# The feed-forward block of a decoder's last stage with its hidden layer laid out by features

**Profile.** The page is one execution under the profiler, slowest core; times in us unless marked ns, Lnnn a source line. Parts: engine busy times, 40 slices in busy tenths (PEclk is TensorE's granted clock), DMA queues, the critical chain, the costliest instruction groups (busy, mean ns, idle before and its releaser), DMA issues.

```text
span 1008.4 us, 23413 instructions
## 1 busy us (share of the span) xinstructions
PE 887.2 (88%) x10199; PEld 613.2 (61%) x10199; DVE 586.3 (58%) x1284; ACT 399.8 (40%) x733; POOL 74.4 (7%) x155
## 2 busy tenths in 40 slices
PE   3999898999998986889879998799999989778995
PEld 2675645777776565358556665377777747543864
DVE  3687645666655265733768756466666444757246
ACT  2655136555650213042345532455555320411531
POOL 3021100000000010000112101000000001000011
PEclk9999999999999998579899999999999999975979
DMA  9000000000000000000010000000000000000000
GB/s 227 3 4 2 0 1 1 2 2 1 2 1 2 1 1 1 1 3 4 0 49 5 3 2 0 1 1 1 2 2 2 1 1 1 1 0 1 4 1 21
DMA packets 14554, 8.94 MB, mean 9 GB/s; under 512 B 5817, under 2 KB 13782, under 8 KB 14454
## 3 DMA queue, kind: packets, MB, share of 16 engines
q1 hardware_dynamic: 14006, 7.40, 2.9%
q10 hardware_dynamic: 256, 0.05, 0.0%
q0 software_dynamic: 192, 0.01, 0.0%
HBM read 6.41 MB, written 1.05 MB: 7 GB/s over the span
## 4 chain that ended last, share of the span: by engine, by line
PE 76%; DVE 14%; ACT 5%; issue 2%; POOL 1%; DMA 1%; SPq 0%; DVEq 0%; ACTq 0%
PE PS L526 62%; PE PS L748 10%; DVE mx L1629 3%; PE PS L612 2%; ACT arena_q L1252 2%; DVE bn L1390 1%; POOL rstd L458 1%; ACT arena_q L1097 1%; DVE mx L1452 1%; DVE arena_w L1457 1%; PE PS L547 1%; DMA arena_w<-in_table_sel 1%; ACT arena_w L1159 1%; ACT arena_q L1246 1%; PE PS L771 1%
## 5 line engine op out<-in xcount | busy, mean ns | idle before, releaser
L526 PE MATMUL PS<-arena_q 128*32 128x64 f32 (+7 forms) x3136 | 227.6, 362 | 17.7 <-ACT arena_q L1097 5.1
L526 PEld LDWEIGHTS PS<-arena_q 128*32 128x32 f32 (+3 forms) x3136 | 130.2, 153 | 78.0 <-DVE mx L1629 28.0
L1097 ACT ACTIVATE arena_w<-PS 128x512 f32<-128x512 f32 x180 | 108.1, 601 | 141.4 <-PE PS L748 117.9
L526 PE MATMUL PS<-arena_w,arena_q 128*64 128x128 f32 (+3 forms) x3200 | 156.7, 260 | 3.8 <-DVE arena_w L1524 1.7
L526 PEld LDWEIGHTS PS<-arena_w,arena_q 128*64 128x64 f32 (+3 forms) x3200 | 117.4, 123 | 48.5 <-issue 45.2
L1515 DVE TENSOR_REDUCE mx<-PS 128x2 f32<-128x1332 f32 x64 | 98.9, 1546 | 69.0 <-PE PS L526 69.0
L748 PE MATMUL PS<-table,arena_w 128*128 128x128 f32 (+1 forms) x768 | 112.8, 283 | 5.8 <-ACT arena_w L1097 5.8
L1200 ACT ACTIVATE arena_w<-PS,nb 128x666 f32<-128x666 f32 x128 | 104.1, 814 | 7.4 <-DVE nb L1517 3.9
L1097 ACT ACTIVATE arena_q<-PS 128x1024 f32<-128x1024 f32 (+6 forms) x68 | 48.9, 745 | 146.4 <-PE PS L526 131.8
L748 PEld LDWEIGHTS PS<-table,arena_w 128*128 128x128 f32 (+1 forms) x768 | 82.0, 142 | 29.6 <-issue 16.1
L1097 ACT ACTIVATE xT<-PS 128x512 f32<-128x512 f32 x20 | 12.0, 598 | 127.0 <-PE PS L547 116.2
(11 more groups left out here) (251 smaller groups left out, 1204.2 us busy)
## 6 DMA issues: line engine op xcount, KB each, us to landing
x_tm<-in_x SPq DMA_DIRECT2D x4, 256.0 KB, 5.5
c_w<-in_L_ffn_weights SPq DMA_DIRECT2D x2, 512.0 KB, 6.9
out_x<-y SPq DMA_DIRECT2D x4, 256.0 KB, 2.3
table<-in_table SPq DMA_DIRECT2D x1, 834.0 KB, 4.4
arena_w<-in_table SPq DMA_DIRECT2D x1, 576.0 KB, 7.3
b_wkv<-in_L_xattn_Wkv SPq DMA_DIRECT2D x1, 512.0 KB, 6.6
c_tm<-in_ctx SPq DMA_DIRECT2D x4, 77.0 KB
arena_w<-in_L_ffn_W_fc SPq DMA_DIRECT2D x1, 256.0 KB, 5.1
```

The source lines that it names most:

```text
L526: return pe.matmul(out_, lhsT, rhs, start=start, stop=stop, skip_group_check=True)
L1097: return act.activation(dst, src, ACT.Copy)
```

**Old kernel.**

| | us |
|---|---|
| median of 3 runs | 1017.37 |
| lowest, highest | 1017.22, 1021.71 |
| the profiled execution's own time | 1010.14 |
| its span | 1008.4 |
| TensorE busy in it | 887.2 (88%) |
| VectorE busy | 586.3 (58%) |
| ScalarE busy | 399.8 (40%) |
| GpSimd busy | 74.4 (7%) |

**Computes.**

```python
def _L1_ffn_ref(x, W_fc, ln_w, ln_b, W_proj):       # W_fc 512x128, W_proj 128x512
    h = jnp.einsum('btd,hd->bth', x, absmean(W_fc)) # weights rounded to -1, 0, 1
    h = jax.nn.gelu(h, approximate=False)
    h = layernorm(h, ln_w, ln_b)                    # over the 512 hidden features
    return jnp.einsum('bth,dh->btd', h, absmean(W_proj))
...
x = _layernorm(x + _L1_ffn_ref(x, L1_ffn_W_fc, L1_ffn_ln_w, L1_ffn_ln_b, L1_ffn_W_proj), axis=-1)
```

**Modification.** The hidden product is formed with the features on partitions (four chunks of 128 features by 512 tokens), by taking a chunk of the weights as the stationary side. The gelu's output goes into the output product as it is. The second weights are multiplied by the norm's weight and centred over the hidden features, once, in the first turn; a 129th column of ones gives each token's sum of the hidden values. VectorE squares the gelu's output and adds the four chunks; a product with ones gives each token's sum of squares. Mean and variance come from these sums, and the inverse standard deviation multiplies the output product as the residual is added. The norm's bias, taken through the second weights, is added to x on GpSimd. The transposes, the copies and the hidden layer's own normalisation are gone. The diff, cut to its core:

```diff
-        wfcT, wpT = sb("f_wfcT", [P, FH]), sb("f_wpT", [P, FC, P])
+        wfcT, wpc = sb("f_wfcT", [P, FH]), sb("f_wpc", [P, FC, P + 1])
+        f_bias = sb("f_bias", [P, P])
...
-        fg = [view(a, 0, NT, FH) for a in arena_q]
-        fhT = [view(a, 2048, FC, S) for a in arena_q]
+        fg = [view(a, 0, FC, S) for a in arena_q]
+        fsq = [view(a, 2048, FC, S) for a in arena_q]
+        fwb = view(arena_q[0], 9000, FC, P)
...
-                for k in range(2, 9):
+                for k in range(2, 7):
                     for s in range(STREAMS):
                         inv_std(k, s)
...
                 for s in range(STREAMS):
+                    pool.wait_ge(turned[s].sem, turned[s].at(turn, 8))
+                    pool.wait_ge(s_fold, 4)
+                    pool.tensor_tensor(x_tm[s][:], x_tm[s][:], f_bias[:].unsqueeze(1).to_broadcast([P, NT, P]),
+                                       ALU.add).then_inc(f_xb[s].sem, 1)
+                for s in range(STREAMS):
+                    inv_std(7, s)
+                    inv_std(8, s)
+                for s in range(STREAMS):
                     pool.wait_ge(stored[s].sem, stored[s].at(turn, 1))
...
                 def f_hidden(s):
                     pe.wait_ge(xT_ready[s].sem, xT_ready[s].at(turn, 8))
-                    for t in range(NT):
-                        mm(bank(s, t), tokens(s, t), wfcT[:]).then_inc(f_h[s].sem, 1)
-
-                def f_turn(s):
-                    pe.wait_ge(normed[s].sem, normed[s].at(turn, 8))
                     for c in range(FC):
-                        for t in range(NT):
-                            m = pe.transpose(bank(s, c)[:, t * P:(t + 1) * P], fg[s][:, t, c * P:(c + 1) * P], ident)
-                    m.then_inc(f_tu[s].sem, 1)
+                        mm(bank(s, c), wfcT[:, c * P:(c + 1) * P], xT[s][:, W:]).then_inc(f_h[s].sem, 1)
 
                 def out_f(s):
-                    pe.wait_ge(f_ea[s].sem, f_ea[s].at(turn, 1))
-                    pe.wait_ge(f_ev[s].sem, f_ev[s].at(turn, 1))
-                    for t in range(NT):
+
+                    pe.wait_ge(f_g[s].sem, f_g[s].at(turn, FC))
+                    for t in range(NT):
+                        to = bank(s, 2 + t // 2)[:, t % 2 * (P + 1):(t % 2 + 1) * (P + 1)]
                         for c in range(FC):
-                            m = mm(bank(s, 3)[:, t * P:(t + 1) * P], fhT[s][:, c, t * P:(t + 1) * P], wpT[:, c, :],
-                                   start=c == 0, stop=c == 3)
+                            m = mm(to, fg[s][:, c, t * P:(t + 1) * P], wpc[:, c, :], start=c == 0, stop=c == 3)
                     m.then_inc(branch[s].sem, 1)
+
+                def square_sums(s):
+                    pe.wait_ge(f_sq[s].sem, f_sq[s].at(turn, 1))
+                    for t in range(NT):
+                        m = mm(bank(s, 1)[:, 2 * t:2 * t + 2], fsq[s][:, 0, t * P:(t + 1) * P], ones[:, 0:2])
+                    m.then_inc(f_sum[s].sem, 1)
+
+                def fold_sums():
+                    pe.wait_ge(s_fold, 2)
+                    for i, w in enumerate((wpc[:, :, 0:P], fwb)):
+                        for c in range(FC):
+                            m = mm(bank(0, 0)[:, i * P:(i + 1) * P], ones[:], w[:, c, :], start=c == 0, stop=c == 3)
+                    m.then_inc(s_fold_pe, 1)
 
...
+                if turn == 0:
+                    fold_sums()
                 for s in both:
                     turn_rows(7, 6, s)
                     e_queries(s)
+                if turn == 0:
+                    pe.wait_ge(s_fold, 4)
...
                     f_hidden(s)
-                for s in both:
-                    f_turn(s)
-                    out_f(s)
+                out_f(0)
+                square_sums(0)
+                square_sums(1)
+                out_f(1)
...
                 def gelu(s):
-                    for t in range(NT):
-                        act.wait_ge(f_h[s].sem, f_h[s].at(turn, t + 1))
-                        act.activation(fg[s][:, t, :], bank(s, t), ACT.Gelu).then_inc(f_g[s].sem, 1)
-
-                def copy_f(s):
-
-                    act.wait_ge(f_tu[s].sem, f_tu[s].at(turn, 1))
-                    for c in (2, 3):
-                        m = affine(fhT[s][:, c, :], bank(s, c), f_w[:, c:c + 1], f_b[:, c:c + 1])
-                    m.then_inc(f_ea[s].sem, 1)
+                    for c in range(FC):
+                        act.wait_ge(f_h[s].sem, f_h[s].at(turn, c + 1))
+                        act.activation(fg[s][:, c, :], bank(s, c), ACT.Gelu).then_inc(f_g[s].sem, 1)
 
...
-                def copy_f(s):
-                    dve.wait_ge(f_tu[s].sem, f_tu[s].at(turn, 1))
-                    for c in (0, 1):
-                        m = dve.tensor_scalar(fhT[s][:, c, :], bank(s, c), f_w[:, c:c + 1], f_b[:, c:c + 1],
-                                              ALU.mult, ALU.add)
-                    m.then_inc(f_ev[s].sem, 1)
+                def fold_weights():
+                    dve.wait_ge(s_setup_act, 5)
+                    for c in range(FC):
+                        m = dve.tensor_scalar(fwb[:, c, :], wpc[:, c, 0:P], f_b[:, c:c + 1], None, ALU.mult)
+                    m.then_inc(s_fold, 1)
+                    dve.wait_ge(s_fold, 1)
+                    for c in range(FC):
+                        m = dve.tensor_scalar(wpc[:, c, 0:P], wpc[:, c, 0:P], f_w[:, c:c + 1], None, ALU.mult)
+                    m.then_inc(s_fold, 1)
+
+                def centre_weights():
+                    dve.wait_ge(s_fold, 2)
+                    dve.wait_ge(s_fold_pe, 1)
+                    dve.scalar_tensor_tensor(out=wpc[:, :, 0:P], in0=bank(0, 0)[:, 0:P].unsqueeze(1).to_broadcast([P, FC, P]),
+                                             scalar=-1.0 / FH, in1=wpc[:, :, 0:P], op0=ALU.mult,
+                                             op1=ALU.add).then_inc(s_fold, 1)
+                    dve.tensor_copy(f_bias[:], bank(0, 0)[:, P:2 * P]).then_inc(s_fold, 1)
+
+                def squares(s):
+
+                    for c in range(FC):
+                        dve.wait_ge(f_g[s].sem, f_g[s].at(turn, c + 1))
+                        m = dve.tensor_tensor(fsq[s][:, c, :], fg[s][:, c, :], fg[s][:, c, :], ALU.mult)
+                    own(s, m)
+                    own(s, dve.tensor_tensor(fsq[s][:, 0:2, :], fsq[s][:, 0:2, :], fsq[s][:, 2:4, :], ALU.add))
+                    m = dve.tensor_tensor(fsq[s][:, 0, :], fsq[s][:, 0, :], fsq[s][:, 1, :], ALU.add)
+                    m.then_inc(f_sq[s].sem, 1)
+
+                def outputs_f(s):
+                    return PS[s][:, 2 * BANK:].rearrange("p (b c) -> p b c", b=2)[:, :, 0:2 * (P + 1)].rearrange(
+                        "p b (i e) -> p b i e", e=P + 1)
+
+                def variance_f(s):
+                    dve.wait_ge(branch[s].sem, branch[s].at(turn, 6))
+                    mean, less = mv[s][:, :, 0], mx[s][:, 0:NT]
+                    own(s, dve.tensor_scalar(mean.rearrange("p (b i) -> p b i", b=2), outputs_f(s)[:, :, :, P], 1.0 / FH, None,
+                                             ALU.mult))
+                    own(s, dve.scalar_tensor_tensor(out=less, in0=mean, scalar=-1.0, in1=mean, op0=ALU.mult, op1=ALU.mult))
+                    dve.wait_ge(f_sum[s].sem, f_sum[s].at(turn, 1))
+                    dve.scalar_tensor_tensor(out=mv[s][:, :, 1], in0=bank(s, 1)[:, 0:2 * NT].rearrange("p (t e) -> p t e", e=2)[:, :, 0],
+                                             scalar=1.0 / FH, in1=less, op0=ALU.mult, op1=ALU.add).then_inc(var_ready[s].sem, 1)
+
+                def residual_f(s):
+                    dve.wait_ge(f_xb[s].sem, f_xb[s].at(turn, 1))
+                    dve.wait_ge(rstd_ready[s].sem, rstd_ready[s].at(turn, 7))
+                    for t in range(NT):
+                        m = dve.scalar_tensor_tensor(out=y[s][:, t, :], in0=outputs_f(s)[:, t // 2, t % 2, 0:P],
+                                                     scalar=rstd[s][:, t:t + 1], in1=x_tm[s][:, t, :], op0=ALU.mult, op1=ALU.add)
+                    own(s, m)
+                    stats(8, s, y[s], NT)
+                    dve.memset(used[s][:], 0.0).then_inc(gate[s].sem, 1)
 
...
+                if turn == 0:
+                    fold_weights()
                 d_mask(0)
...
+                if turn == 0:
+                    centre_weights()
                 for s in both:
...
-                def hidden_stats(s):
-                    for t in range(NT):
-                        dve.wait_ge(f_g[s].sem, f_g[s].at(turn, t + 1))
-                        m = dve.bn_stats(bn[s][:, t, :], fg[s][:, t, :])
-                    own(s, m)
-                    dve.memset(spacer[:], 0.0)
-                    for t in range(NT):
-                        m = dve.bn_aggr(mv[s][:, t, :], bn[s][:, t, :])
-                    m.then_inc(var_ready[s].sem, 1)
-
-                def residual_f(s):
-
-                    residual(6, 8, s, 1.0, ALU.mult)
```

(66 more changed lines are left out.)

**Predicted.** The last stage was taken as one dependent chain through both streams. Its 3.9 us gain, counted twice as 7.8, less 0.4 for folding, gave 1017.4 - 7.4 = 1010.0 us, between 1006.5 and 1014.0.

**After the run.** New time over old: 0.9904, so faster.

The changed kernel took 1009.38 us (median of 9 executions) against 1017.22 us before (9 executions), 7.8 us less. The ratio is 0.9904, with a 95% interval of 0.9874 to 0.9934: about 9.8 us less, between 6.7 and 12.8. In the second comparison, on another occasion, the medians were 1006.57 and 1016.64 us, ratio 0.9891 (0.9835 to 0.9948).

The account below looks back on a forecast made before the run.

Parts of the forecast that it names:

- The gap in front of the first output product: Last stage, TensorE from 984.60 to 989.18 us: said to vanish, output product 0 following the hidden product at 984.6.
- the second gap: Last stage, TensorE ahead of the second output product, begun at 996.63 us: filling work removed, that product ending at 994.2.
- The products of squares: Last stage, TensorE between the output products: two square sums of 8 passes each, about 1.0 us, ending at 990.4.
- The longer tail behind the product: After output product 1: variance 0.4, GpSimd 1.3, queueing 0.3, residuals 1.1, statistics 1.4, power 1.3, last normalisation 1.1 us.
- Per turn: Last stage of a turn: its end falls at 1001.1 instead of 1005.0 us, a gain of 3.9 us.
- the gain counts twice: Both turns: the first has the same chain and its end releases the next turn's load, so 7.8 us.
- The folding: Once-only weight preparation: about 2 us more on TensorE, where it waits 2.81 us for VectorE anyway; charged 0.4 us.
- The strongest way to the other side: Low clock for both output products and next turn's start, folding not hidden: about 1021 us; chance of slower 0.06.
- One step of the prediction: Last stage: transposes, copies and hidden normalisation fill TensorE's gaps, and the change removes them all.

**Why the prediction was right.**

The kernel became 7.8 to 10.1 us faster by the medians; 7.4 us were predicted (1010.0 us, measured 1009.38 and 1006.57).

The cause is the order of dependence in the last stage, more than the amount of work. Before the change TensorE had to wait for row statistics, inverse deviation and normalisation of the hidden layer before it could go on from the hidden product to the output product; with the normalisation applied behind the product, TensorE goes from one to the other without a wait. From the end of the second stream's hidden product to the end of the last output product it was 15.84 us and is 8.93 us; 4.5 us of the difference were waits. Two runs show that this is what counts. With the changed kernel's own instructions in another order on TensorE, so that the output products again wait for VectorE, the kernel took 1021.89 us, 15.3 us more than the changed kernel and more than the kernel before (1016.64 beside it). With the normalisation moved behind the product but all transposes and copies kept, it took 1006.87 us against the changed kernel's 1006.57: the whole gain. (That run also sets both streams' transposes ahead of both output products; by the rows of the kernel before this order alone would give nothing, but that is an estimate and wasn't run.)

Point by point:

- The gap in front of the first output product was said to be all removed: true, 4.58 us before, of which 2.61 us were waits and 1.97 us transposes, are now none; the second gap (1.90 us of waiting, 1.91 us of transposes) now holds the sums of squares alone.
- The products of squares were put at 1.0 us each, with the end of the second output product 9.6 us behind the hidden product's end: they took 1.84 us for both, and it ended 8.93 us behind.
- The longer tail behind the product (variance, GpSimd's power, its queueing, scaled residuals) was put at 6.9 us, with 0.3 us of queueing. It took 7.34 us. GpSimd began the second stream's variance 0.38 us after it was ready (998.12 behind 997.74), since it was busy with the other stream; for the first stream it was 0.08 us.
- Per turn, 3.9 us were predicted; 4.11 and 4.14 us came. That the gain counts twice, since the stage's end releases the next turn's load, held: the first turn's stretch runs up to the next turn's second load being turned.
- The folding was charged 0.4 us. The stretch that holds it was 95.64 to 95.77 us in three traces before and 95.10 and 95.17 in two traces after (95.69 in the run with the square sums first): it cost nothing.
- Not in the sum: something is given back at the start of the second turn. TensorE now waits for both loads, 2.75 and 3.43 us, instead of for one, 4.19 us, and more of its first products run at 1.2 GHz behind that. From the first stream's query product to its latent product it is 519.11 - 513.48 = 5.63 us, against 519.56 - 514.78 = 4.78 us: 0.85 us. The sum by the traces is then 8.25 - 0.85 plus 0.5 from the folding's stretch, 7.9 us, which lies within both intervals. That 7.4 us came so near is in part luck: the 0.85 us left out and the 0.9 us by which the folding was overcharged cancel.
- The strongest way to the other side, TensorE idle and granted the low clock for the output products and the next turn's start, did not come about for the output products: the changed kernel's took 3.74 and 3.82 us, as before. For the next turn's start it came about in part, the 0.85 us above (mean granted clock 0.88 over the first turn's changed stretch, 1.00 before). And it is real: in the run with the output products behind the square sums, 3.10 us of idle time were followed by output products that took 9.87 us for 64 passes instead of 7.56 us.

One step of the prediction gave the change too much credit: it named transposes and copies among what fills the gaps, as if their removal were needed for the gain. The run that keeps them shows that it isn't. Without the wait they fit in, 3.66 us of transposes in the second turn, which let the output products end 1.7 us later than in the changed kernel (10.65 against 8.93 us behind the hidden product); and the row statistics that come with that layout are known before the product ends, which saves 2.2 us of tail (5.13 against 7.34 us).

A reader who holds only one trace of each kernel would see spans of 1008.4 and 1007.8 us and no gain. The gain was hidden by dips of the granted clock in stages that both kernels share: the same 371.6 us stretch of the kernel before took 381.0 and 374.6 us in two more executions. Cutting both traces at the same instructions separates the two.

**What to carry to other kernels.**

A normalisation that stands between two products can be applied behind the second one (centre the weights once, scale the output by the inverse deviation), as here; the gain is the wait that it takes from TensorE, so look at what passes between the end of one product and the start of the next. Work that the same layout brings with it, transposes and copies here, may be free once the wait is gone; test the reordering by itself before rewriting the layout. Whatever is moved behind the last product lengthens the tail, so statistics that don't depend on that product should be under way before it ends.

**What the runs showed of the hardware.**

TensorE's granted clock differs between executions of one kernel even where TensorE is busy nearly all the time: 0.99, 0.96 and 0.98 over the same fourth stretch of the kernel before (343 to 352 us of matmul in 372 to 381 us). By the clock records it was at 1.2 GHz for 10.2, 30.7 and 16.6 us of that stretch, whose length differs by up to 9.4 us. What triggers such a dip wasn't tried.

A GpSimd addition that reads and writes SBUF holds up some VectorE instructions. In the changed kernel's timeline, VectorE and then GpSimd:

```profile
979.25 2.05 DVE L1420 TENSOR_SCALAR x_tm<-y,mv,rstd 128x128 f32<-128x128 f32 x4 [1.40 <-POOL rstd L463]
...
983.15 0.69 DVE L1686 TENSOR_TENSOR arena_q<-arena_q 128x512 f32<-128x512 f32 x1 [0.49 <-ACT arena_q L1282]
984.01 1.67 DVE L1686 TENSOR_TENSOR arena_q<-arena_q 128x512 f32<-128x512 f32 x1 [0.17 <-ACT arena_q L1282]
```

```profile
979.18 1.26 POOL L501 TENSOR_TENSOR x_tm<-x_tm,f_bias 128x512 f32<-128x512 f32 x1
983.86 1.26 POOL L501 TENSOR_TENSOR x_tm<-x_tm,f_bias 128x512 f32<-128x512 f32 x1 [3.42 <-PE PS L560]
```

The square that begins under GpSimd's addition takes 1.67 us instead of 0.69; it ends 0.56 us after the addition does (985.12), as if it had begun there. The normalisation of four tiles beside the other addition takes 2.05 us instead of the 1.12 us of the kernel before. Not every instruction suffers: in the run with the transposes kept, the row statistics of a 128x512 tile took 0.69 us under the same addition, as they do without it. The Trainium skill, "SBUF — State Buffer", section "Who interferes with whom", says that a VectorE instruction with two SBUF inputs contends with a GpSimd instruction that reads SBUF; the trace agrees for the square, 1.67 against 0.69 us. It cost nothing here: the squares were summed at 987.66 us for stream 0, and TensorE took them up at 991.63; for stream 1 at 992.05, and TensorE came to them at about 992.5 (halfway through its 1.84 us of sums), without a wait.

The folding's products, 2 us of work in a place where TensorE had been idle, may also have kept the clock up. The next stage's query product for the second stream took 1.12 to 1.13 us in three of the four traces with the folding, and 2.07 to 2.08 us in the fourth and in every trace without it. With one exception in four this is not settled.
